# The last pairs' chain in another order, in a fused decoder layer kernel

## The diff under test

DRAIN is put in another order, with other numbers of idle matmuls, and the orders of DVE, ACT and GpSimd are changed to go with it: head_norm of Y and Z and scatter(A) change places, as do add_heads(Y), weigh(Z) and head_sums(Z) with their neighbours. The last pair gets a `u` of its own, in the words of `pT`, so ACT's copies of its U no longer wait for var2 of Y. ACT rounds the first expert's first part in step 3 of the last pair, ahead of its copy of the last pT, and DVE subtracts that part before it reads the last output projection. The rest of the second expert's first part goes from DVE to GpSimd, behind `y_rows_ready`; the fill at the end has 36 matmuls in place of 55.

```diff
@@ -146,7 +146,8 @@
         bo_rep = carve(arena2, D)
         assert off[0] == 6400
         AUG = P + 2
-        u = carve(arena2, 2 * KC * AUG).rearrange("p (n e) -> p n e", e=AUG)
+
+        u2 = [area.rearrange("p (n e) -> p n e", e=AUG) for area in (carve(arena2, 2 * KC * AUG), pT[:, 0:2 * KC * AUG])]
         gmax, softp = [carve(arena2, 2 * S)[0:XH, :] for _ in range(2)]
 
 
@@ -392,9 +393,12 @@
                     of("k", i + 1, 2) + of("w", i, 0, 1))
 
         A, Y, Z = PAIRS - 3, PAIRS - 2, PAIRS - 1
-        DRAIN = [("w", Z, 1, 0), ("C", Z), ("w", Z, 1, 1), ("N", A), ("T", Y), ("L", A), ("X", Z), ("U", Y, 0), ("G", Z),
-                 ("R", A), ("U", Y, 1), ("T", Z), ("B", Z), ("S", Z), ("U", Z, 0), ("U", Z, 1), ("N", Y), ("L", Y),
-                 ("R", Y), ("N", Z), ("L", Z), ("R", Z)]
+        DRAIN = [("w", Z, 1, 0), ("C", Z), ("w", Z, 1, 1), ("T", Y), ("X", Z), ("U", Y, 0), ("G", Z), ("U", Y, 1), ("N", A),
+                 ("L", A), ("B", Z), ("S", Z), ("T", Z), ("R", A), ("U", Z, 0), ("U", Z, 1), ("N", Y), ("L", Y), ("N", Z),
+                 ("L", Z), ("R", Y), ("R", Z)]
+
+        def u_of(p):
+            return u2[p == Z]
 
         def step(s):
 
@@ -582,16 +586,16 @@
                 pool.wait_ge(w_split, part + 1)
                 load_raw(1, part)
 
-            def rest_of_second():
-
-                both = w_ring[:, 1, W_WORDS:2 * W_WORDS].rearrange("p (g k n) -> p g k n", k=2, n=D)
-                pool.wait_ge(y_rows_ready, 1)
-                pool.wait_ge(w_rounded, 4)
-                pool.tensor_tensor(both[:, :, 1, :], w_raw[:, KC * F:2 * KC * F].rearrange("p (g n) -> p g n", n=D),
-                                   both[:, :, 0, :].bitcast(F32), ALU.subtract).then_inc(w_split, 1)
-                pool.wait_ge(w_split, 4)
-                for part in range(2):
-                    load_raw(2, part)
+            def rest_of_second(part):
+
+                n = (512, D)[part]
+                both = w_ring[:, 1, part * W_WORDS:(part + 1) * W_WORDS].rearrange("p (g k n) -> p g k n", k=2, n=n)
+                pool.wait_ge(w_rounded, part + 3)
+                pool.tensor_tensor(both[:, :, 1, :], w_raw[:, part * KC * F:(part + 1) * KC * F]
+                                   .rearrange("p (g n) -> p g n", n=n), both[:, :, 0, :].bitcast(F32), ALU.subtract)\
+                    .then_inc(w_split, 1)
+                pool.wait_ge(w_split, part + 3)
+                load_raw(2, part)
 
             def split(e, part):
 
@@ -672,25 +676,27 @@
                         load_bias(0)
                         for part in range(2):
                             load_raw(0, part)
-            scale_xn(A)
-            rstd_of_pair(Z)
             for b in range(2):
                 mask(Y, b)
+            rstd_of_pair(Z)
+            scale_xn(A)
             load_bias(1)
-            scatter(A)
+            load_after_first(0)
             head_norm(Y)
-            load_after_first(0)
+            load_after_first(1)
             for b in range(2):
                 mask(Z, b)
+            scatter(A)
             both_norms(Y)
+            head_norm(Z)
             scale_xn(Y)
-            load_after_first(1)
-            head_norm(Z)
             both_norms(Z)
             load_bias(2)
             scatter(Y)
             scatter(Z)
-            rest_of_second()
+            pool.wait_ge(y_rows_ready, 1)
+            for part in range(2):
+                rest_of_second(part)
             for part in range(2):
                 split(2, part)
             pool.wait_ge(route_ready, 1)
@@ -938,12 +944,12 @@
                 for _ in range(n):
                     pe.matmul(bank[6][:, 0:P], ident[:, :], ident[:, :], start=True, stop=True)
 
-            pauses = {("N", A): 10, ("T", Y): 4, ("L", A): 6, ("R", A): 3, ("U", Z, 0): 22, ("R", Y): 20, ("N", Z): 34,
-                      ("R", Z): 20}
+            pauses = {("X", Z): 13, ("L", A): 3, ("B", Z): 20, ("R", A): 4, ("U", Z, 0): 4, ("N", Y): 24, ("L", Y): 3,
+                      ("N", Z): 14, ("L", Z): 3, ("R", Y): 5, ("R", Z): 14}
             for un in DRAIN:
                 fill(pauses.get(un, 0))
                 run([un])
-            fill(55)
+            fill(36)
 
 
             def slot_transposes(j, z):
@@ -1076,10 +1082,10 @@
                     nc.scalar.copy(gtok[:, p % 2, :], src[:, 0:4 * XH]).then_inc(freed, 1)
                 elif kind == "U":
                     b, = a
-                    if p > 0:
+                    if 0 < p < Z:
                         act.wait_ge(var2_ready, p)
                     u_b = src[:, 0:KC * AUG].rearrange("p (c e) -> p c e", c=KC)
-                    nc.scalar.copy(u[:, KC * b:KC * (b + 1), :], u_b)
+                    nc.scalar.copy(u_of(p)[:, KC * b:KC * (b + 1), :], u_b)
                     nc.scalar.activation(xn_all[:, 2 * p + b, :].rearrange("p (c e) -> p c e", c=KC), u_b[:, :, 1:P + 1],
                                          ACT.Square).then_inc(freed, 1)
 
@@ -1165,6 +1171,8 @@
                         decays(i - 2, 1)
                     if s == 1 and i >= 3:
                         choice_exp(i - 3)
+                    if (i, s) == (Z, 3):
+                        round_early(0, 0)
                     act.wait_ge(pT_done, n + 1)
                     nc.scalar.copy(pT, ps_pT).then_inc(pT_copied, 1)
                     copies(after[:1])
@@ -1180,15 +1188,14 @@
                 decays(Y, b)
             copy_unit(("C", Z))
             act.wait_ge(wo_done, B)
-            for part in range(2):
-                round_early(0, part)
+            round_early(0, 1)
+            copy_unit(("X", Z))
+            for b in range(2):
+                copy_unit(("U", Y, b))
             copy_unit(("N", A))
-            copy_unit(("X", Z))
+            soft_gates(Z)
+            exp_of_m(Z)
             choice_exp(A)
-            copy_unit(("U", Y, 0))
-            soft_gates(Z)
-            copy_unit(("U", Y, 1))
-            exp_of_m(Z)
             copy_unit(("S", Z))
             for b in range(2):
                 decays(Z, b)
@@ -1197,10 +1204,11 @@
             for b in range(2):
                 copy_unit(("U", Z, b))
             copy_unit(("N", Y))
+            copy_unit(("N", Z))
             choice_exp(Y)
+            act.wait_ge(var2_ready, PAIRS)
             for part in range(2):
                 round_early(1, part)
-            copy_unit(("N", Z))
             choice_exp(Z)
 
             def round_xg(j, par):
@@ -1333,15 +1341,13 @@
                                              float(HD) ** -0.5, to, ALU.mult, ALU.mult)\
                         .then_inc(ring_free[place[un][odd][0]], 1)
 
-            u_v = u[:, :, 1:P + 1].rearrange("p n (z e) -> p n z e", z=2)
-
             def head_sums(p):
                 for b in range(2):
                     read(dve, ("U", p, b))
                 sq = xn_all[:, 2 * p:2 * p + 2, :].rearrange("p b (h e) -> p (b h) e", h=XH)
                 for z in range(2):
                     heads = slice(z, None, 2)
-                    last = dve.tensor_tensor(den[:, heads], u[:, :, z * (P + 1)], gtok[:, p % 2, 2 * XH + z::2], ALU.max)
+                    last = dve.tensor_tensor(den[:, heads], u_of(p)[:, :, z * (P + 1)], gtok[:, p % 2, 2 * XH + z::2], ALU.max)
                 chain.link(last)
                 chain.link(dve.tensor_scalar(den[:, :], den[:, :], MLSTM_EPS, None, ALU.add))
                 dve.reciprocal(rden[:, :], den[:, :])
@@ -1352,6 +1358,7 @@
 
             def add_heads(p):
                 h2 = xres[:, 2 * p:2 * p + 2, :]
+                u_v = u_of(p)[:, :, 1:P + 1].rearrange("p n (z e) -> p n z e", z=2)
                 dve.wait_ge(rsq_ready, p + 1)
                 chain.link(dve.tensor_tensor(rden[:, :], rden[:, :], rsq[:, :], ALU.mult))
                 chain.link(dve.tensor_tensor(u_v, u_v, rden[:, :].rearrange("p (n z) -> p n z", z=2).unsqueeze(3)
@@ -1359,7 +1366,7 @@
                 chain.link(dve.tensor_tensor(u_v, u_v, rms_rep[:, :].unsqueeze(1).unsqueeze(1)
                                              .broadcast_to([P, 4, 2, HD]), ALU.mult))
                 h4 = h2.rearrange("p b (c e) -> p (b c) e", c=KC)
-                chain.link(dve.tensor_tensor(h4, h4, u[:, :, 1:P + 1], ALU.add))
+                chain.link(dve.tensor_tensor(h4, h4, u_of(p)[:, :, 1:P + 1], ALU.add))
                 for b in range(2):
                     last = dve.bn_stats(stats2[:, b, :], xres[:, 2 * p + b, :])
                 chain.link(last)
@@ -1521,29 +1528,28 @@
                     if s == 3:
                         read_wo(i, 0)
             rest_o(STEPS * PAIRS - 1)
-            both_norms(A)
+            rest_early(0, 0)
             read_wo(Z, 1)
             moments(Z)
+            weigh(Y)
             normalise(Z)
-            weigh(Y)
-            rest_early(0, 0)
+            both_norms(A)
+            rest_early(0, 1)
+            head_sums(Y)
+            read_gates(Z)
+            gate_sums(Z)
```

(13 more changed lines are left out.)

## The program it belongs to

```python
x = layernorm(x + attention(x))            # 16 heads of 64, over 16 x 128 tokens of 256, @ Wo + bo
x = layernorm(x + mlstm(x, ctx, ctx))      # 4 heads: gates, decay matrix exp(log_d - m), RMS norm of each head
# mixture of experts, 8 experts, the best 2 of each token
xn = (x - mu) * rsqrt(var + eps) * gamma + beta
probs = softmax(xn @ Wr + br); scores, idx = top_k(probs, 2)
full[e] = relu(xn @ W1[e] + b1[e]) @ W2[e] + b2[e]
c = relu(b1) @ W2 + b2                     # of each expert
out = sum_k scores[k] * (full[idx[k]] - c[idx[k]] + c.sum())
x = layernorm(x + (x + out))
```

## Baseline

| what | before |
|---|---|
| median time of 3 runs | 774.41 us |
| profiled execution | 772.59 us, span 770.8 us |
| PE busy | 701.1 us (91%) |
| DVE busy | 471.3 us (61%) |
| ACT busy | 333.5 us (43%) |
| POOL (GpSimd) busy | 269.1 us (35%) |
| mean granted clock of TensorE, 396 to 404 us | 0.52 |
| the same, 428 to 452 us | 1.00 |

### One profiled run, no edit

How to read it: one execution, slowest core, us unless ns; L and a number is a source line. 1 busy time by engine, 2 the same in 40 slices (tenths; PEclk the granted TensorE clock), 3 DMA queues, 4 the chain that set the end, 5 groups by cost and what they waited for, 6 DMA issues and landing times.

```text
span 770.8 us, 15170 instructions
## 1 busy us (share of the span) xinstructions
PE 701.1 (91%) x5128; PEld 609.8 (79%) x5129; DVE 471.3 (61%) x1085; ACT 333.5 (43%) x992; POOL 269.1 (35%) x227
## 2 busy tenths in 40 slices
PE   4699999999999999998989989999999999999860
PEld 4689787888989798886869978888888888788640
DVE  4243536586877778587778855555555555555465
ACT  4566666676766667767423112212222222122202
POOL 2300000120604223050644555177067200478973
PEclk9999999999999999999777999999999999999955
DMA  8358485651011010100513244155134311112233
GB/s 305 101 168 293 146 269 173 220 175 43 29 29 56 15 50 22 44 28 16 191 55 110 68 159 151 48 160 175 41 118 157 119 35 40 64 40 83 76 100 119
DMA packets 67681, 82.68 MB, mean 107 GB/s; under 512 B 5884, under 2 KB 59688, under 8 KB 67624
## 3 DMA queue, kind: packets, MB, share of 16 engines
q1 hardware_dynamic: 58984, 52.54, 21.3%
q0 software_dynamic: 8640, 29.38, 11.8%
HBM read 45.04 MB, written 36.86 MB: 106 GB/s over the span
## 4 chain that ended last, share of the span: by engine, by line
PE 72%; POOL 9%; ACT 7%; DVE 6%; issue 4%; DMA 1%; POOLq 0%; ACTq 0%; SPq 0%; DVEq 0%
PE bank L996 12%; PE bank L748 8%; PE bank L749 7%; PE bank L750 7%; PE bank L868 4%; PE bank L966 4%; PE bank L968 4%; PE bank L967 4%; PE bank L939 4%; PE bank L976 4%; PE bank L905 3%; PE bank L917 3%; ACT arena L1096 3%; POOL arena L717 3%; POOL arena L726 1%
## 5 line engine op out<-in xcount | busy, mean ns | idle before, releaser
L996 PE MATMUL bank<-w_ring,hidT_hi 128*128 x320 | 119.8, 408 | 1.2 <-DVE hidT_lo L1637 1.2
L1214 ACT ACTIVATE hidT_hi<-bank 128x512 fp32r<-128x512 f32 x80 | 43.5, 596 | 172.3 <-PE bank L976 168.1
L1096 ACT ACTIVATE arena<-bank,negmx 128x128 f32<-128x128 f32 x256 | 90.8, 377 | 7.0 <-DVE negmx L1249 7.0
L996 PE MATMUL bank<-w_ring,hidT_lo 128*128 x320 | 83.3, 281 | 0.0
L1610 DVE TENSOR_TENSOR arena<-bank,b_rep 128x512 f32<-128x512 f32 x80 | 55.3, 692 | 40.9 <-PE bank L968 40.5
L1616 DVE TENSOR_REDUCE work<-bank 128x256 f32<-128x512 f32 x40 | 27.7, 691 | 78.0 <-PE bank L996 78.0
L966 PE MATMUL bank<-w_ring,xgT_hi 128*128 x160 | 66.8, 417 | 4.6 <-DVE xgT_lo L1629 2.8
L996 PEld LDWEIGHTS bank<-w_ring,hidT_hi 128*128 128x128 f32 x320 | 60.1, 188 | 12.6 <-issue 1.6
L623 POOL TENSOR_TENSOR rsq<-ssq,neghalf 128x8 f32<-128x8 f32 x8 | 13.2, 1646 | 158.4 <-DVE ssq L1351 158.2
L1255 DVE RECIPROCAL rinv<-rsum 128x8 f32<-128x8 f32 x32 | 6.5, 203 | 94.7 <-ACT arena L1096 89.9
L968 PE MATMUL bank<-w_ring,xgT_lo 128*128 x160 | 63.0, 393 | 0.0
(11 more groups left out here) (252 smaller groups left out, 1901.8 us busy)
## 6 DMA issues: line engine op xcount, KB each, us to landing
xg_dram<-zeros SPq DMA_DIRECT2D x9, 2176.0 KB, 9.4
w_raw<-in_L_ffn_W_dram POOLq DMA_DIRECT2D x16, 1024.0 KB, 6.5
y_dram<-zeros SPq DMA_DIRECT2D x2, 2560.0 KB, 10.6
work<-xg_dram SPq DMA_DIRECT2D x40, 128.0 KB, 2.1
y_dram<-work SPq DMA_DIRECT2D x40, 128.0 KB, 1.7
b_rep<-in_L_ffn_b_dram POOLq DMA_DIRECT2D x8, 512.0 KB
work<-gmax_dram SPq DMA_DIRECT2D x14, 256.0 KB, 3.8
arena<-in_x_dram SPq DMA_DIRECT2D x8, 256.0 KB, 2.7
```

Of the source, the lines that this page charges most:

```text
L996: last = pe.matmul(o, l, r, start=c == 0 and l is both[0], stop=c == FC - 1 and l is both[0])
L1096: last = nc.scalar.activation(probs[:, n % 2, h * S:(h + 1) * S], ps_score[:, h * S:(h + 1) * S], ACT.Exp, bias=negmx[:, n % 2, h:h + 1], ...
```

## A guess before measuring

The prediction took a chain of short operations of the last three pairs, mostly on DVE, as the bound. Plus 4 us at the last slots less 1.4 us at the end gave 776.9 us, between 772.8 and 780.0 us.

## On the chip

Run time went up by 0.72%.

The changed kernel took 779.93 us, the median of 6 runs (777.81 to 781.77), against 774.39 us before on the same chip: the ratio is 1.0072, with an interval of 1.0056 to 1.0088. It is slower by 5.5 us. The forecast was 776.9 us. Two single executions further down that took far longer, at a much lower granted clock (1277.6 us of one changed kernel, 1007.7 us of the kernel before), are outside the ratios.

What follows compares the result with a forecast made beforehand.

Steps and rivals of the forecast that it cites:

- the time taken off DVE: Behind the last pairs: 2.3 us of subtraction leaves DVE, and another of 3.3 us loses about 1 us of excess.
- sum of DVE's work behind the copy: Behind DVE's last rest_o: some 51 us of work and 6 us of waits, last slots 3.5 to 4.5 us later.
- nothing changes behind the start: Expert tiles, once rows are scattered and loaded: what follows their start should not change; no loss or gain counted.
- 4 less 1.4: Whole kernel: last slots plus 4 us, less 1.4 us from the shorter last fill, some 2.5 us slower.

Runs made afterwards that it cites:

- equally fast kernel: The kernel before with only the rest of the second expert's first part moved from DVE to GpSimd; 774.66 us, ratio 0.9996.

## Looking back

### Why the prediction had the direction right and the size too small

**The cause is ACT's wait for a load.** The forecast was that ACT's rounding of the first expert's first weights, now ahead of its last pT copy (the copy that PE's last weighted sums of the attention wait for), would hold that copy by 6 to 7 us, since the load lands late. It did: ACT waited 10.44 us for the load and the copy came 6.6 us later against its transposes. Put into the kernel before by itself, that one move took the time from 775.0 to 784.1 us. With the early rounding and subtraction both put back to their old places and the rest of the change kept, the kernel took 776.4 us against 775.5 us, a ratio of 1.0006 (0.9986 to 1.0026), while the whole change has 1.0072. This is the main cause: some 5 of the 5.5 us, or 3 to 7 us by the two intervals (an estimate). That it is the rounding and not the subtraction rests on the kernel before with the rounding alone moved, and on the changed kernel's trace, where DVE waited another 1.75 us for PE behind its early subtraction.

**The step that failed is the time taken off DVE.** The prediction's sum of DVE's work behind the copy had the last slots (the last step ahead of the scatters) 3.5 to 4.5 us late. They were 5.7 us late against the trace of the kernel before (71.6 us behind the start of the last pT transposes, 66.0 us there), and 4.0 us against the trace of an equally fast kernel (67.6 us), so single traces do not settle how late they are. Two sizes that the sum subtracted were not there. The first is 2.3 us for the second expert's subtraction, which leaves DVE. With only that moved to GpSimd in the kernel before, the kernel took 774.7 us against 775.0 us, the ratio was 0.9996, and DVE waited 4.07 us for PE's last router logits in its place. A row of busy time was counted as a gain without a look at the wait that ends behind it. The second is 1 us from another subtraction, 3.3 us long where its equals take 2.3 us: it took 3.30 us again, with the second of GpSimd's two scaling operations of a pair (1.26 us) still running beside it. With both sizes at nothing the forecast would have been 2.6 plus 3.3, or 5.9 us. That this is near the measured 5.5 us is no proof, as the rest of the sum was not tested term by term.

**Other operations of DVE were stretched as well.** In the new order GpSimd scales the next to last pair while DVE adds the heads of the last, and a product that takes 0.69 us elsewhere took 1.64 us. DVE and then GpSimd, timeline of the changed kernel:

```profile
418.12 0.69 DVE L1366 TENSOR_TENSOR arena<-arena,rms_rep 128x512 f32<-128x512 f32 x1
...
426.27 0.69 DVE L1364 TENSOR_TENSOR arena<-arena,rden 128x512 f32<-128x512 f32 x1
427.00 1.64 DVE L1366 TENSOR_TENSOR arena<-arena,rms_rep 128x512 f32<-128x512 f32 x1
...
426.29 1.80 POOL L639 TENSOR_TENSOR arena<-arena,norms 128x512 f32<-128x512 f32 x1
```

The Trainium skill, page "GPSIMD Engine Reference", in its table of properties, says that GpSimd's interfaces to SBUF are shared with VectorE, with contention for VectorE's instructions with two SBUF inputs. The trace agrees in part: the product has two such inputs, and it is longer by 0.95 us beside the GpSimd operation, which is longer too (1.80 us against 1.26 us for another pair). But the product just ahead of it, at 426.27 us, also has two and kept its 0.69 us beside the same operation. No run isolated it.

**The end gave back what was forecast.** The shorter last fill was to give back about 1.4 us; the distance from the last slots to the first tile fell from 11.3 to 9.6 us, 1.7 us. In each of the three other traces with 36 idle matmuls at the end it is 9.5 to 9.7 us.

**That nothing changes behind the start was wrong in the trace.** The first tile took 6.18 us up to the second tile's transposes, 4.55 us before, since its matmuls ran at 0.63 us apiece instead of 0.39 us for a part of it. That is 1.6 us, and no term of the prediction had it. The granted clock over the first tile (456.4 to 462.6 us) was 0.72, a mixture of the two levels (2.4 and 1.2 GHz), where it had been 1.00. The tile began at the full clock and lost it at about 459 us, behind 0.95 us and 1.33 us in which PE waited. The Trainium skill, page "TensorE: Matmul & The Clock Gate", Part 1, says that the throttled state is the default and that activity releases it. The trace agrees as far as fewer idle matmuls and one more wait stand ahead of the first tile here. Elsewhere it does not bear that out: with the rounding behind the last copies and 14 more idle matmuls, the granted clock from 404 to 420 us was 0.53 and 0.50 although PE was busy for 8.00 and 7.62 of each 8 us. What decides is open: with 40 idle matmuls at the end instead of 36 the kernel took 779.95 us and the first tile stayed slow, and a kernel whose last fill ended 0.89 us ahead of the rows, much as this one's 0.95 us, kept the full clock. The kernel with both early steps put back had the same slow first tile in its trace and still no measurable loss, so how often the other executions have it is not known.

**The pieces add up only roughly.** By the two traces 5.7 us to the last slots, less 1.7 us, plus 1.6 us is 5.6 us, against 5.5 us measured. The agreement is partly luck: the profiled executions themselves are 7.7 us apart (780.26 and 772.59 us), with 1.4 us of it ahead of the change, and against the trace of the equally fast kernel the same pieces give 4.0 less 1.7 plus 1.6, or 3.9 us. The forecast was 4 less 1.4, so 2.6 us. What it lacked is a delay of DVE's chain that two terms had taken off, and the clock of the first tile; the split between them is not shown. That 779.9 us still lies inside the stated range, 0.1 us below its upper end, is luck.

**The clock can hide the cause of a loss.** With ACT's rounding moved from ahead of the last pT copy to just behind the last copies, the 6.6 us at the copy were back, but the kernel took 779.3 us. PE came to the transposes of the last pair's attention result after 3.42 us without work, and that unit with the sums and gates behind it ran for the most part at the lower clock (0.59 granted from 392 to 400 us), 8.0 us where the changed kernel took 4.9 us. With 14 more idle matmuls in that gap and nothing else, it took 775.1 us against 775.0 us before. An edit that repairs the cause can thus look as if it did nothing.

### What to carry to other kernels

Work that waits for a transfer should not be put ahead of work on the chain merely because its engine is idle there: take the transfer's landing from the trace (here 7.9 us behind its issue, 6.7 and 7.2 us in two other traces), add the work, and compare with the time at which the chain needs the engine. Before an operation is counted as a gain when it leaves a busy engine, look at which wait ends right behind it. And when an order is changed, the numbers of idle matmuls belong to the old gaps: look at the granted clock behind each gap in the new trace before judging the order itself.

### What was not expected

A gap of 3.42 us in PE's work, filled with 14 idle matmuls, was worth 4 us of the whole kernel (779.3 to 775.1 us), more than the gap itself is long. The lower clock also holds DVE and ACT, which wait for PE's results, and with them the last slots (3.2 us) and the first tile (2.4 us).

Single traces of this kernel differ by more than the effects of some edits. With the second expert's subtraction alone moved, the first tile started 1.7 us later, counted from the last pT transposes of the attention, than in the trace of the kernel before, while the times of 10 and 25 runs had the ratio 0.9996; the kernel with both early steps put back has losses of 2.0 us up to the first tile and 1.6 us in it in its trace, and a ratio of 1.0006. The profiled execution of the kernel before took 772.59 us, below its medians of 774.4 to 775.5 us, so sums from one trace against it lean to the slow side.
